# When the score rows of a graph attention head are turned and sent, and how side products are dealt

### What does this kernel compute?

```python
def gat_conv(x, src, dst, W, a_src, a_dst, bias, H, C, n):
    h = (x @ W).reshape(n, H, C)
    s_src = (h * a_src).sum(-1)
    s_dst = (h * a_dst).sum(-1)
    e = jax.nn.leaky_relu(s_src[src] + s_dst[dst], NEG_SLOPE)
    emax = jax.ops.segment_max(e, dst, num_segments=n)
    ee = jnp.exp(e - emax[dst])
    denom = jax.ops.segment_sum(ee, dst, num_segments=n)
    alpha = ee / denom[dst]
    out = jax.ops.segment_sum(alpha[:, :, None] * h[src], dst, num_segments=n)
    return out.reshape(n, H * C) + bias
out1 = gat_conv(x_norm, src, dst, W1, a_src1, a_dst1, b1, H1, C1, N)
out2 = gat_conv(out1, src, dst, W2, a_src2, a_dst2, b2, H2, C2, N)
```

### Which lines change?

TensorE now turns the rows of head m at the very step at which VectorE finishes their columns, after that step's side products and ahead of the wait for the step's tile; before, it did so one step later and ahead of the side products. ScalarE copies and sends them a step sooner. In the second layer's start VectorE takes seven side products instead of four before the first `largest`, and none instead of three after the tenth; TensorE's number there stays fifteen.

```diff
-        SIDE_START2 = (3, 4, 11, 9)
+        SIDE_START2 = (3, 7, 8, 9)
...
                 for n in range(first, first + H):
                     for st in range(NT):
                         j = n * NT + st
+                        side_units(sides(n - first, st))
                         for m in range(n + 1, first + H):
-                            if st and rows_place(m) == (n, st - 1):
+                            if rows_place(m) == (n, st):
                                 pe.wait_ge(s_dst, m + 1)
                                 turn_rows(AB[m], abrows[0:T])
-                        side_units(sides(n - first, st))
                         pe.wait_ge(s_pt, j + 1)
...
                         for m in range(n + 1, first + H):
+                            if st > 0 and rows_place(m) == (n, st - 1):
+                                take_rows(AB[m])
                             if st > 1 and rows_place(m) == (n, st - 2):
-                                take_rows(AB[m])
-                            if st > 2 and rows_place(m) == (n, st - 3):
                                 send_rows(m)
```

### Where does the old version spend its time?

How to read it: one execution, slowest core, us unless ns; L and a number is a source line. 1 busy time by engine, 2 the same in 40 slices (tenths; PEclk the granted TensorE clock), 3 DMA queues, 4 the chain that set the end, 5 groups by cost and what they waited for, 6 DMA issues and landing times.

```text
span 1640.0 us, 21951 instructions
## 1 busy us (share of the span) xinstructions
PE 1555.6 (95%) x8501; PEld 1034.3 (63%) x8502; DVE 811.2 (49%) x1539; ACT 335.1 (20%) x493; POOL 250.7 (15%) x234
## 2 busy tenths in 40 slices
PE   6999999999899999998989999999999999999995
PEld 4466666557779999998987555444444444444442
DVE  7545447998867899984887433111111111111111
ACT  2321112001223255560372110100100000001000
POOL 1087820000000000000000027111111111111111
PEclk9999999999999999999979999999999999999998
DMA  9900020000004536213111318925629211613415
GB/s 268 339 2 1 2 61 1 1 1 1 1 1 117 160 80 187 58 26 84 32 46 59 144 44 170 327 63 197 221 52 323 92 48 53 211 42 122 136 30 193
DMA packets 85337, 163.79 MB, mean 100 GB/s; under 512 B 18874, under 2 KB 48816, under 8 KB 85001
## 3 DMA queue, kind: packets, MB, share of 16 engines
q1 hardware_dynamic: 66903, 119.07, 22.6%
q0 software_dynamic: 12096, 23.27, 6.3%
q10 hardware_dynamic: 6258, 20.40, 4.6%
HBM read 127.75 MB, written 37.56 MB: 101 GB/s over the span
## 4 chain that ended last, share of the span: by engine, by line
PE 62%; DVE 11%; POOL 8%; DMA 7%; issue 6%; SPq 3%; ACT 1%; DVEq 1%; ACTq 0%; POOLq 0%
PE bank L803 28%; POOL slot_table L1312 7%; PE bank L1629 6%; PE bank L1667 5%; PE bank L1531 5%; PE bank L1588 3%; PE bank L713 2%; DVE arena L2388 2%; PE bank L1467 2%; SPq L372 2%; DVE arena L2357 2%; PE bank L1414 2%; PE bank L1715 1%; DMA arena<-out_dram,arena 1%; DVE arena L2333 1%
## 5 line engine op out<-in xcount | busy, mean ns | idle before, releaser
L803 PE MATMUL bank<-arena 128*64 128x384 f32 x3312 | 540.7, 488 | 2.3 <-DMA arena<-in_L_ffn_w_down_dram 1.7
L803 PEld LDWEIGHTS bank<-arena 128*64 128x64 f32 x3312 | 237.1, 137 | 294.2 <-issue 291.4
L1156 DVE SCALAR_TENSOR_TENSOR arena<-bank,arena 64x384 f32<-64x384 f32 x88 | 50.3, 610 | 355.2 <-DMA arena<-out_dram,arena 214.4
L1667 PE MATMUL bank<-arena 125*125 125x198 f32 (+1 forms) x1200 | 193.9, 323 | 11.0 <-DVE arena L2357 10.8
L1667 PEld LDWEIGHTS bank<-arena 125*125 125x125 f32 x1200 | 187.3, 198 | 15.5 <-DVE arena L2357 15.2
L1629 PE MATMUL bank<-arena 128*125 128x192 f32 x960 | 163.7, 328 | 4.7 <-DVE arena L2310 3.8
L1629 PEld LDWEIGHTS bank<-arena 128*125 128x125 f32 x960 | 157.6, 189 | 5.5 <-DVE arena L2310 4.1
L1312 POOL DMA_INDIRECT slot_table<-arena x80 | 110.1, 1376 | 104.5 <-issue 104.5
L2194 DVE TENSOR_TENSOR arena<-arena,bank 125x417 f32 x186 | 109.4, 588 | 27.2 <-PE bank L1467 18.9
L2388 DVE SCALAR_TENSOR_TENSOR arena<-arena 125x1250 f32<-125x1250 f32 x60 | 90.8, 1514 | 10.6 <-ACT arena L1904 10.6
L664 POOL MEMSET arena<- 1x2500 f32 x1 | 2.2, 2177 | 598.3 <-DVE arena L2340 598.3
(11 more groups left out here) (307 smaller groups left out, 1528.2 us busy)
## 6 DMA issues: line engine op xcount, KB each, us to landing
arena<-in_L_ffn_w_gate_dram SPq DMA_DIRECT2D x9, 2304.0 KB, 9.3
arena<-in_L_ffn_w_up_dram SPq DMA_DIRECT2D x9, 2304.0 KB, 10.6
arena<-in_L_ffn_w_down_dram SPq DMA_DIRECT2D x9, 2304.0 KB
arena<-score_rows ACTq DMA_DIRECT2D x18, 585.9 KB
expert_in<-arena SPq DMA_DIRECT2D x23, 384.0 KB, 9.6
arena<-expert_in ACTq DMA_DIRECT2D x23, 384.0 KB, 6.0
arena<-in_L_mix_w_qkv_dram SPq DMA_DIRECT2D x2, 2304.0 KB, 17.7
xn_columns<-arena SPq DMA_DIRECT2D x1, 3750.0 KB, 15.0
```

Source lines behind the costliest of these rows:

```text
L803: ins = tp.matmul(ps[bank][HP * h:HP * h + HP, 0:384], frm[:, b, k, HP * h:HP * h + HP], ew[h][i][:, k, n * 384:(n + 1) * 384], start=(k = ...
L1667: ins = tp.matmul(ps[bank][0:T, c * width:(c + 1) * width], ptile[0:T, j % NPT, dt * T:(dt + 1) * T], values(n - first, st), start=(st == ...
```

### What were the times without the change?

| what | value |
|---|---|
| median of three runs | 1650.14 us |
| profiled execution, its own time | 1642.05 us |
| its span | 1640.0 us |
| TensorE (PE) busy | 1555.6 us, 95% |
| VectorE (DVE) busy | 811.2 us, 49% |
| ScalarE (ACT) busy | 335.1 us, 20% |
| TensorE busy, 565 to 600 us (first head) | 34.95 of 35 us |
| TensorE busy, 704 to 752 us (fourth head) | 47.41 of 48 us |
| TensorE busy, 752 to 770 us (second layer's start) | 14.18 of 18 us |
| TensorE busy, 828 to 842 us (between the last two heads) | 10.20 of 14 us |

### What was expected?

Until about 750 us busy TensorE was taken to bound the heads, then VectorE's steps and the score rows' way. Terms -3.6 - 3.3 + 1.5 = -5.4 us gave 1644.8 us, range 1640 to 1650.

### Faster or slower?

Change in run time: -0.25%.

| what | before | after |
|---|---|---|
| median of twenty runs | 1646.72 us (1641.53 to 1651.68) | 1643.53 us (1638.09 to 1647.55) |
| span of the profiled execution | 1640.0 us | 1637.8 us |

The ratio of the times is 0.9975, with a 95% interval of 0.9965 to 0.9986: about 4.1 us faster (0.0025 x 1646.72), between 2.3 and 5.8. The median of before that the prediction started from, 1650.14 us, was that of three runs; twenty give 3.4 us less. Each ratio in this text is the one on record, with its interval; the quotient of two medians is another estimate and can differ from it (here 0.9981, which would be 3.2 us).

The account below looks back on a forecast made before the run.

Parts of the forecast that it names:

- Second layer's start: Second layer's start: with seven side products taken before the wait, turning follows VectorE at once, 3.6 us off the path.
- Between the last two heads: Last head's start: rows sent a step earlier save 1.67 us of transfer wait and as much again, 3.3 us.
- as much again: Between the last two heads: an estimate for ScalarE's block behind the late turn, as much as the 1.67 us wait.
- First head: First head: TensorE waits about 2.8 us for a side product's PSUM bank; some given back, 1.5 us loss kept.
- The other two transitions of the first layer: First layer's other two transitions: they lie behind a busy TensorE and give little.
- The sum: Whole kernel: -3.6 - 3.3 + 1.5 = -5.4 us, which the tail should keep: 1644.8 us.
- The way to the other side: First head's stall costs +5.6, last transition gains nothing; with -3.6 and noise 1654 us; slower given 0.07.

Follow-up runs that it names:

- the new dealing alone: The kernel before, with only the new dealing of the second layer's side products: 1642.09 us median, ratio 0.9985 (0.9972 to 0.9998).

### Why the direction was right, and which terms of the sum were off

The kernel became about 4.1 us faster (ratio 0.9975, 0.9965 to 0.9986). The main cause is two waits on the way of the score rows that became shorter: at the second layer's start the turn (TensorE turning a head's score rows) comes 3.54 us sooner, since VectorE takes more side products ahead of its wait, and the last head begins 3.35 us sooner, since its rows are turned and sent a step early. Against that, a new wait in the first head, with the lower clock behind it, cost 4.29 us. From the first head's first tile to the first matmul of the layers' output, one profiled execution of each went from 316.94 to 314.00 us. With the second head's rows alone turned early, the kernel took 1.0020 of the time before (1.0004 to 1.0037); with all of the change but that, 0.9963 (0.9948 to 0.9978), and the stretch just named took 309.90 us.

- **Second layer's start, forecast 3.6 us.** I said that with seven side products taken ahead of the wait for the score row, TensorE would run through and the turn follow VectorE at once. It did: from the turn of the layer's own scores to that of the fifth head's rows 32.26 us instead of 35.80, so 3.54 us. What I left out is that TensorE now stands 2.65 us ahead of the turn, and may come back at a lower clock. In the profiled execution of the change the nine products behind the turn then took 19.15 us at a granted clock of 0.64 in the first 4.2 us, and 1.5 us of the gain was lost; with the new dealing alone they took 17.72 us at 1.00, and all was kept.
- **Between the last two heads, forecast 3.3 us.** The size was right: from the fifth head's second tile to the last head's start 25.14 us instead of 28.49, so 3.35 us; with this head's rows alone early, 25.13. The time of that run (0.9990, 0.9978 to 1.0003) leaves its size open, the trace does not. Of the mechanism, the 1.67 us of waiting for the transfer went as read. The other half, "as much again" for ScalarE's block behind the late turn, was a guess that came out partly by luck. ScalarE did wait 2.11 us for the turn before the change, but because the tile ahead of the turn ran at a granted clock of 0.50 and took 4.52 us. In an execution of the run with the second head's rows alone moved, so with the old order here, this tile took 3.76 us, ScalarE waited 1.35 us, and the stretch was 27.88 us: the block, and so a part of the gain, hangs on the clock.
- **First head, forecast a loss of 1.5 us.** I said that TensorE would wait about 2.8 us for the PSUM bank of a side product, and that "some of that is given back in later short waits of TensorE in the first layer; I keep 1.5 us". This is the term that was off. The stand was as read, 2.75 us, but the tile behind it took 5.19 us instead of 3.52, at a granted clock of 0.67; I had put the clock at nothing. Of these 4.42 us almost nothing came back: up to the second head's second tile the loss is 4.29 us (64.14 against 59.85), and the stretch behind it is as long with the stand as without (125.39 and 125.38 us). It is the main loss: with the second head's rows put back, the first of these stretches took 59.88 us.
- **The other two transitions of the first layer, forecast "give little".** They gave 1.84 us (125.39 against 127.23), with the second head's rows put back 1.85. About half of it is a wait that I had not read. In the kernel before, a side product in the bank of the turned rows stood 0.88 us until ScalarE had copied them, because the turn came right ahead of it. Turned after the side products, the rows are copied while a tile is multiplied. A smaller part lies at the fourth head's start, where ScalarE no longer waits for its score rows (before, 1.44 us) nor TensorE for the first tile (0.35 us).
- **The sum.** I had -5.4 us; the timed difference is about -4.1 us, and its interval, 2.3 to 5.8 us, holds 5.4, so the time alone does not refute the sum. The traces speak against it, as far as one execution of each can: -2.9 us. The first layer's net loss was 2.45 us (4.29 - 1.84) where I kept 1.5, and the clock behind the turn took 1.5. That the predicted 1644.8 us lies so near the measured 1643.53 is in part luck: it was counted from 1650.14 us; counted from the later median of before, the same sum gives 1641.3.

The wait of 0.88 us named above, in the timeline of the kernel before (L1566 is the turn, L1629 the side product, L1840 ScalarE's copy):

```profile
627.13 0.27 PE L1566 MATMUL bank<-arena 125*20 125x125 f32 x1
628.28 2.19 PE L1629 MATMUL bank<-arena 128*125 128x192 f32 x12 [0.88 <-ACT arena L1840]
```

The way to the other side that I named was +5.6 us in the first head, the stall carried whole and as much again because VectorE starves, with no gain at the last transition. In the first head most of that came (4.29 us): the stall, and behind it a loss for another reason, not VectorE starving but the clock. It did not decide the end, since the last transition gained what it should.

What stays open: whether the timed difference (about 4.1 us) is larger than the traced one (2.9) because the clock stays up behind the turn in part of the executions, as it did in one of the three traces with the new dealing, or by chance; the timed interval holds both. Open too is a cheaper order in the first head. The rows there were ready at 576.65 us, ahead of the side product (578.02) whose bank the turn then waited for until 582.89; no run turned them between. There the side product might have to wait for ScalarE's copy of the rows instead.

### What carries over to other kernels?

When an instruction is moved ahead in an engine's order of work, list every wait that it brings along, not only the one that it is moved for: in the first head the rows had long been ready, and the wait for the PSUM bank of a side product set the price. Moving one call in a loop over heads was four different moves here, for the rows of the second, third, fourth and last head; the banks fall differently in each, so price and test them one by one. And count a stand of TensorE by the stretch up to the next common point, not by its idle time alone, since the work behind it may run slower.

### What did the runs show of the hardware that was not expected?

The granted clock behind the same stand is not always the same. Behind a stand of 2.65 us ahead of the same turn it was 0.64 and 0.63 in two traces, over 4.2 and 4.6 us, and 1.00 in a third. Such a drop cost 1.5 us here (23.95 against 22.45 us up to the fifth head's second tile), and it shows only in the granted clock and in the mean duration of a matmul, since TensorE counts as fully busy in it. The kernel before had such drops too, so one of them can hide in the baseline that a forecast starts from: 0.50 behind the 2.84 us ahead of the fifth head's fifth tile, which took 4.52 us instead of 2.42, and 0.83 over the 9.3 us behind the 3.82 us at the second layer's start.
